# Flamingo cross-attention and experts on one core: maxima scores in pairs of heads, and float32 work moved behind the values

## The edit

The scores for the maxima are made in pairs of heads: each call of `scores` uses two 32-row tiles and two banks, and the two sets of banks alternate, so `row_max` takes two heads at a time and runs twice as often. The second pair of a block stands between its second transposed scores and its values. The VectorE-bound side tasks `heads_t`, `wo` and `logits`, in plain float32, move from the middle of the block to behind the values and the ScalarE-bound task; `max_t` stays in the middle, behind the first pair. The maxima are now formed one block earlier relative to their transpose. That transpose becomes a float32r matmul with a float32r identity. Left out below are the declaration and the first copy of that identity, and waits whose counts double with the number of pairs.

```diff
@@ -30,6 +30,7 @@
 KBUFS = 5
 UNITS = G * 8
 BLOCKS = UNITS // HG
+PAIRS = 2 * BLOCKS
 LEAD = 5
 HALVES = 2 * B
 UNITS_E = MT * 2
@@ -106,7 +108,7 @@
         mask_sum = sb("mask_sum", [P, 1])
         all_kept = sb("all_kept", [1, 1], I32)
         maxes = sb("maxes", [P, 2, QT, G, HG])
-        neg_m = sb("neg_m", [P, 2, QT, P])
+        neg_m = sb("neg_m", [P, 2, QT, P], F32R)
         out_g = sb("out_g", [P, G, NQ])
         dead = sb("dead", [P, 3, QT])
         inv = sb("inv", [P, 2, H])
@@ -142,7 +144,7 @@
         q_rows = nc.dram_tensor("q_rows", (2, H, R, NQ), F32, kind="Internal").ap()
 
         banks = ctx.enter_context(nc.psum_tensor("banks", [P, 8, CH], F32))
-        sc = banks[:, 0:4, :]
+        sc = [banks[:, 0:2, :], banks[:, 2:4, :]]
         st = [banks[:, n, :] for n in (4, 5, 6)]
         ov = banks[:, 7, 0:NQ]
         hid = [banks[:, 0:2, :], banks[:, 2:4, :]]
@@ -167,7 +169,9 @@
         ORDER = [("max_t", 0)]
         for k in range(B * BLOCKS):
             for_act, for_dve = passing(k // BLOCKS, k % BLOCKS)
-            ORDER += [("unit", HG * k), ("unit", HG * k + 1), for_dve, ("unit", HG * k + 2), ("unit", HG * k + 3), for_act]
+            is_max = for_dve is not None and for_dve[0] == "max_t"
+            ORDER += [("unit", HG * k), ("unit", HG * k + 1), for_dve if is_max else None, ("unit", HG * k + 2),
+                      ("unit", HG * k + 3), for_act, None if is_max else for_dve]
         ORDER = [item for item in ORDER if item]
         place = {item: n for n, item in enumerate(ORDER)}
 
@@ -721,23 +725,23 @@
 
             def row_max(s):
 
-                b, g, qt = s // BLOCKS, s % BLOCKS // 2, s % 2
-                if s % BLOCKS == 0 and b >= 2:
+                b, g, qt, i = s // PAIRS, s % PAIRS // 4, s % 4 // 2, 2 * (s % 2)
+                if s % PAIRS == 0 and b >= 2:
                     dve.wait_ge(xbo_ok, b - 1)
                 dve.wait_ge(sc_full, s + 1)
-                dve.tensor_reduce(maxes[:, b % 2, qt, g, :], sc, AX_X, ALU.max).then_inc(max_done, 1)
+                dve.tensor_reduce(maxes[:, b % 2, qt, g, i:i + 2], sc[s % 2], AX_X, ALU.max).then_inc(max_done, 1)
 
             def minus_max(m):
 
-                dve.wait_ge(max_done, 4 * (m + 1))
+                dve.wait_ge(max_done, 8 * (m + 1))
                 if m >= 2:
                     dve.wait_ge(mt_full, m - 1)
                 top = maxes[:, m // 2 % 2, :, 2 * (m % 2):2 * (m % 2) + 2, :]
                 col = neg_m[:, m % 2, :, :].rearrange("p q (i r) -> p q i r", r=R)[:, :, :, 0:4].rearrange(
                     "p q i (g s) -> p q g i s", s=2)
-                dve.tensor_scalar(col[:, :, :, :, 0].bitcast(F32R), top, -1.0, None, ALU.mult).then_inc(negm_hi, 1)
+                dve.tensor_scalar(col[:, :, :, :, 0], top, -1.0, None, ALU.mult).then_inc(negm_hi, 1)
                 dve.wait_ge(negm_hi, m + 1)
-                dve.tensor_tensor(col[:, :, :, :, 1], top, col[:, :, :, :, 0], ALU.add).then_inc(negm_ok, 1)
+                dve.tensor_tensor(col[:, :, :, :, 1], top, col[:, :, :, :, 0].bitcast(F32), ALU.add).then_inc(negm_ok, 1)
 
             def shift(m):
 
@@ -847,22 +852,26 @@
             dve.wait_ge(flag_full, 1)
             dve.tensor_scalar(all_kept[0:1, 0:1], banks[0:1, 7, 0:1], 0.0, None, ALU.is_equal).then_inc(flag_ok, 1)
             dve.wait_ge(minus_ok, 3)
-            for n in range(LEAD - 1):
-                row_max(n)
+            for s in range(2 * (LEAD - 1)):
+                row_max(s)
             minus_max(0)
             shift(0)
+            for s in range(2 * (LEAD - 1), 2 * LEAD):
+                row_max(s)
             for k in range(B * BLOCKS):
                 b, kk = k // BLOCKS, k % BLOCKS
-                n = k + LEAD - 1
+                task, at = passing(b, kk)[1] or ("", 0)
+                n = k + LEAD
                 if n < B * BLOCKS:
-                    row_max(n)
+                    row_max(2 * n)
+                if task == "max_t":
+                    shift(at)
+                if n < B * BLOCKS:
+                    row_max(2 * n + 1)
                     if n % 4 == 3:
                         minus_max(n // 4)
-                task, at = passing(b, kk)[1] or ("", 0)
                 if task.startswith("heads_t"):
                     normalise(at, int(task[-1]))
-                if task == "max_t":
-                    shift(at)
                 if task == "wo":
                     residual(at)
                     x1_statistics(at, 0)
@@ -1008,7 +1017,7 @@
             def transpose_max(m, bank):
                 pe.wait_ge(negm_ok, m + 1)
                 for q in range(QT):
-                    last = pe.transpose(bank[:, q * P:(q + 1) * P], neg_m[:, m % 2, q, :], ident[:, :])
+                    last = pe.matmul(bank[:, q * P:(q + 1) * P], neg_m[:, m % 2, q, :], ident_r[:, :], start=True, stop=True)
                 last.then_inc(mt_full, 1)
 
             def transpose_weights(half, out):
@@ -1023,21 +1032,22 @@
 
             def scores(s, masked):
 
-                b, g, qt = s // BLOCKS, s % BLOCKS // 2, s % 2
-                if qt == 0:
+                n = s // 4
+                b, g, qt, first = n // G, n % G, s % 4 // 2, 2 * (s % 2)
+                if s % 4 == 0:
                     if g == 0:
                         pe.wait_ge(ld_q[b % 2], 64 * (b // 2 + 1))
                         if masked:
                             pe.wait_ge(maskq_ok, b + 1)
-                    pe.wait_ge(ld_k[s // 2 % KBUFS], 64 * (s // 2 // KBUFS + 1))
-                wait(pe, max_done, s)
+                    pe.wait_ge(ld_k[n % KBUFS], 64 * (n // KBUFS + 1))
+                wait(pe, max_done, s - 1)
                 if masked:
-                    for i in range(HG):
-                        pe.matmul(sc[:, i, :], ident_b[:, :], maskq[:, b % 2, qt, :], start=True, stop=False)
-                for i in range(HG):
-                    tile = slice(R * i, R * (i + 1))
-                    last = pe.matmul(sc[:, i, :], q_stack[tile, b % 2, g, qt * P:(qt + 1) * P], k_pad[s // 2 % KBUFS][tile, i, :],
-                                     start=not masked, stop=True)
+                    for i in range(2):
+                        pe.matmul(sc[s % 2][:, i, :], ident_b[:, :], maskq[:, b % 2, qt, :], start=True, stop=False)
+                for i in range(2):
+                    tile = slice(R * (first + i), R * (first + i + 1))
+                    last = pe.matmul(sc[s % 2][:, i, :], q_stack[tile, b % 2, g, qt * P:(qt + 1) * P],
+                                     k_pad[n % KBUFS][tile, first + i, :], start=not masked, stop=True)
                 last.then_inc(sc_full, 1)
 
             def scores_t(u, masked):
@@ -1071,29 +1081,27 @@
                 last.then_inc(pv_done, 1)
 
             tasks = {"xn_t": transpose_xn, "k": project_k, "q": project_q, "v": project_v, "attn_t": transpose_attn,
-                     "x1_t": transpose_x1, "max_t": transpose_max, "wo": project_o, "logits": route}
+                     "x1_t": transpose_x1, "wo": project_o, "logits": route}
 
             def attention(masked):
-                for n in range(LEAD - 1):
-                    scores(n, masked)
+                for s in range(2 * (LEAD - 1)):
+                    scores(s, masked)
                 transpose_max(0, next_bank("max_t", 0))
-                scores(LEAD - 1, masked)
+                for s in range(2 * (LEAD - 1), 2 * LEAD):
+                    scores(s, masked)
                 for k in range(B * BLOCKS):
                     for_act, for_dve = passing(k // BLOCKS, k % BLOCKS)
+                    name, at = for_dve or ("", 0)
                     scores_t(HG * k, masked)
                     scores_t(HG * k + 1, masked)
-                    if for_dve:
-                        name, at = for_dve
-                        if for_dve == ("logits", 0):
-                            pe.wait_ge(ld_c, 64)
-                        if name.startswith("heads_t"):
-                            transpose_heads(at, int(name[-1]), next_bank(name, at))
-                        else:
-                            tasks[name](at, next_bank(name, at))
                     if k + LEAD < B * BLOCKS:
-                        scores(k + LEAD, masked)
+                        scores(2 * (k + LEAD), masked)
+                    if name == "max_t":
+                        transpose_max(at, next_bank(name, at))
                     scores_t(HG * k + 2, masked)
                     scores_t(HG * k + 3, masked)
+                    if k + LEAD < B * BLOCKS:
+                        scores(2 * (k + LEAD) + 1, masked)
                     if k % 2:
                         values(k // 2, 0)
                         values(k // 2, 1)
@@ -1102,7 +1110,13 @@
                         values(k // 2 - 1, 3)
                     if for_act:
                         tasks[for_act[0]](for_act[1], next_bank(*for_act))
-                pe.wait_ge(max_done, B * BLOCKS)
```

(17 more changed lines are left out.)

## What the kernel has to compute

```python
x = x + tanh(g_xattn[0]) * mha(layernorm(x), ctx, ctx, mask)   # x 8x256x128, ctx 8x512x128
# mha, 16 heads of 8: q, k, v = projections with biases
scores = einsum("bqhd,bkhd->bhqk", q, k) / sqrt(8)
attn = softmax(where(mask, scores, -inf))
# ... attn @ v, output projection
x = x + tanh(g_ffn[0]) * ffn(layernorm(x))
# ffn: softmax router over 16 experts, the best 4 weighted; expert: gelu(x @ w1 + b1) @ w2 + b2, 128 -> 256 -> 128
```

## Where the time went without the edit

| | |
|---|---|
| median of 3 runs | 504.19 us |
| the profiled execution | 505.53 us, span 503.4 us |
| busy, share of the span | TensorE 86%, its weight loads 60%, VectorE 76%, ScalarE 63%, GpSimd 34% |
| 100 to 160 us (attention): busy of 60 us | TensorE 55.86, VectorE 44.08, ScalarE 41.91; granted clock 1.00 |
| the chain that ended last, by engine | VectorE 45%, TensorE 41%, issue 7% |
| its largest lines in the attention | `row_max` (L728) 13%, transposed scores (L1055) 9%, values (L1069) 8%, `scores` (L1039) 5% |

### One profiled run, no edit

The page is one execution under the profiler, slowest core; times in us unless marked ns, Lnnn a source line. Parts: engine busy times, 40 slices in busy tenths (PEclk is TensorE's granted clock), DMA queues, the critical chain, the costliest instruction groups (busy, mean ns, idle before and its releaser), DMA issues.

```text
span 503.4 us, 8046 instructions
## 1 busy us (share of the span) xinstructions
PE 434.7 (86%) x2908; PEld 300.7 (60%) x2908; DVE 380.7 (76%) x460; ACT 319.2 (63%) x481; POOL 168.7 (34%) x267
## 2 busy tenths in 40 slices
PE   4328799899998999999898685699999999999994
PEld 2104465565555555656565454478777777777783
DVE  6278776867777776788772463849999999999985
ACT  2404676667776776767677265447777777777772
POOL 6311254426465263650413234202233322222200
PEclk9655999999999999999999598789999999999999
DMA  7696334534444362331200050042323232433202
GB/s 249 192 249 149 105 83 115 165 81 136 107 114 128 85 177 65 103 99 37 69 0 3 4 169 0 18 156 83 106 104 106 104 105 104 151 137 131 85 1 86
DMA packets 34472, 52.37 MB, mean 104 GB/s; under 512 B 9104, under 2 KB 20768, under 8 KB 32704
## 3 DMA queue, kind: packets, MB, share of 16 engines
q1 hardware_dynamic: 33040, 51.04, 33.2%
q10 hardware_dynamic: 1392, 0.80, 0.6%
HBM read 41.20 MB, written 11.40 MB: 104 GB/s over the span
## 4 chain that ended last, share of the span: by engine, by line
DVE 45%; PE 41%; issue 7%; ACT 3%; POOL 2%; DMA 1%; DVEq 1%; ACTq 0%; POOLq 0%
DVE k_pad L895 14%; DVE maxes L728 13%; DVE probs L891 9%; PE banks L1055 9%; PE banks L1069 8%; PE banks L1039 5%; PE banks L1150 4%; PE banks L977 2%; PE banks L970 2%; PE banks L1011 1%; PE banks L1137 1%; PE banks L1139 1%; PE banks L1138 1%; PE banks L989 1%; PE banks L966 1%
## 5 line engine op out<-in xcount | busy, mean ns | idle before, releaser
L565 ACT ACTIVATE probs<-banks 128x512 f32<-128x512 f32 x256 | 137.7, 598 | 66.8 <-PE banks L1055 65.8
L728 DVE TENSOR_REDUCE maxes<-banks 128x4 f32<-128x2048 f32 x64 | 146.3, 2286 | 23.2 <-PE banks L1039 23.1
L1055 PE MATMUL banks<-q_shift,k_pad 128*128 128x256 f32 x512 | 100.4, 319 | 6.2 <-DVE logits L771 6.1
L1150 PE MATMUL banks<-k_pad,w_hi 128*128 128x512 f32 x256 | 93.7, 408 | 9.8 <-DVE k_pad L895 9.0
L891 DVE TENSOR_TENSOR probs<-probs,v_one 128x1024 f32<-128x1024 f32 x64 | 81.2, 1269 | 18.0 <-ACT probs L635 8.1
L1055 PEld LDWEIGHTS banks<-q_shift,k_pad 128*128 128x128 f32 x512 | 72.5, 195 | 36.1 <-issue 17.9
L895 DVE TENSOR_TENSOR k_pad<-probs,k_pad 128x1024 fp32r<-128x1024 f32 x63 | 89.3, 1418 | 0.8 <-ACT k_pad L641 0.7
L635 ACT ACTIVATE probs<-banks,b 128x1024 f32<-128x1024 f32 x64 | 71.6, 1118 | 28.1 <-PE banks L1139 28.1
L641 ACT ACTIVATE k_pad<-probs 128x1024 fp32r<-128x1024 f32 x64 | 67.9, 1061 | 25.6 <-PE banks L1150 21.2
L1069 PE MATMUL banks<-probs,v_one 128*32 128x256 f32 x1024 | 70.2, 393 | 0.0
L1150 PEld LDWEIGHTS banks<-k_pad,w_hi 128*128 128x128 f32 x256 | 48.8, 190 | 26.8 <-DVE k_pad L895 14.3
(11 more groups left out here) (126 smaller groups left out, 412.9 us busy)
## 6 DMA issues: line engine op xcount, KB each, us to landing
v_one<-expert_weights SPq DMA_DIRECT2D x12, 1024.0 KB, 4.7
k_pad<-k_rows SPq DMA_DIRECT2D x128, 64.0 KB, 2.0
k_rows<-k_hi SPq DMA_DIRECT2D x16, 256.0 KB, 3.1
q_stack<-q_rows SPq DMA_DIRECT2D x32, 128.0 KB, 2.8
w_raw<-in_experts SPq DMA_DIRECT2D x16, 256.0 KB, 4.8
v_one<-expert_weights SPq DMA_DIRECT2D x8, 512.0 KB, 5.1
ctx_t<-in_ctx_t SPq DMA_DIRECT2D x8, 256.0 KB, 2.9
k_rows<-k_lo SPq DMA_DIRECT2D x8, 256.0 KB, 3.0
```

The costliest lines, as they stand in the source:

```text
L565: act.activation(probs[:, kt:kt + 2, i, :], bank_of("unit", u).rearrange("p (k q) -> p k q", k=2), ACT.Exp, scale=SCALE).then_inc(exp_done, 1)
L728: dve.tensor_reduce(maxes[:, b % 2, qt, g, :], sc, AX_X, ALU.max).then_inc(max_done, 1)
L1055: last = pe.matmul(bank[:, s * NQ:(s + 1) * NQ], k_pad[u // 8 % KBUFS][:, i, (kt + s) * P:(kt + s + 1) * P], q_shift[:, u // 16 % 2, g % 2 ...
L1150: last = pe.matmul(out, wt[:, n, w], gt[:, k % 2, g], start=False, stop=True, skip_group_check=True)
```

## Expected

TensorE was taken as almost full (55.86 of 60 us busy). Per batch, 1.6 us of waits plus 1.2 of grouping less 1.6 for pairs nets 1.2, near 10 us over eight; prologue some 2. Taken in part: 497 us, range 487 to 507.

## On the chip

New time over old: 1.026, so slower.

The changed kernel takes 517.47 us (514.98 to 521.09, 4 runs) against 504.50 us before in the same comparison: a ratio of 1.026, with a 95% interval of 1.022 to 1.030. It is 13 us slower; the forecast was 497 us, in a range of 487 to 507. The profiled execution took 514.98 us, the shortest of the four.

The account below looks back on a forecast made before the run.

Parts of the forecast that it names:

- 0.30 us for a pair: Scores for the maxima on TensorE: a pair of tiles holds it 0.30 us, against 0.43 us for four.
- the strongest way to the other side: Scores for the maxima: a pair costs the full 0.43 us, adding 3.4 us a batch; then about 509 us; slower overall 0.20.
- the extra cost: Scores for the maxima on TensorE: two pairs instead of four tiles add about 0.2 us a block, 1.6 us a batch.
- double-buffered scores and maxima one block earlier: TensorE's visible waits in attention, about 2 us a batch: two banks in turn and earlier maxima remove, say, 1.6 us.
- grouping float32 work behind the values: TensorE's side tasks in attention: 0.2 us saved for each of six, 1.2 us a batch.
- the 0.59 us: Four float32 transposes in mid-block hold up the next scores 0.59 us, against 0.19 us for two behind the values.
- new waits: Side tasks just before the next block's first scores share its three banks, so waits return; no size given.

## Review

### Why the prediction was wrong

**The main cause: a pair of heads costs TensorE as much as a set of four.** The change makes the scores for the maxima for two heads at a time instead of four, so TensorE enters its 32-row tiles twice as often. Each entry holds it for 0.43 us before the next matmul, with four tiles before the change and with two after it. Eight more entries add 8 times 0.43 = 3.44 us to a batch of eight blocks, on an engine that was already busy for 55.86 of 60 us; added up from the timelines, the entries of a batch hold TensorE for 3.49 us before and 6.89 us after. With scores and maxima back at four heads, and all else as changed, the kernel took 500.96 us instead of 517.47.

**Why a pair is not half of a set.** Issuing one matmul more in each pair, on a tile already in use, added 0.23 us a time, and halving the columns took away only 0.12 us of the 0.43. So about 0.23 us is the streaming of 512 columns, which two or four tiles share, and about 0.20 us is a fixed cost of going into the tiles and out again. The weight loads (PEld) of the changed kernel show a part of it:

```profile
141.82 0.18 PEld L1049 LDWEIGHTS banks<-k_pad,q_stack 32*128 32x128 f32 x2
142.25 0.54 PEld L1065 LDWEIGHTS banks<-q_shift,k_pad 128*128 128x128 f32 x4 [0.24 <-issue]
```

Behind a pair the weights of the next full-height matmuls begin to load only when these matmuls start, 0.24 us after the pair's own loads have ended. The third matmul on a tile in use had its weights loading 0.11 us after the pair started, 0.23 us ahead of its own start. The Trainium skill, page "TensorEngine Tiling (Array Packing)", section "Key Properties", says that a change of tiling mode drains TensorE; a fixed cost for each entry agrees with it. No run here separated the way in from the way out.

**The step that failed.** The prediction reckoned 0.30 us for a pair, since four tiles side by side should take little more than two. The premise was right and the conclusion false: what is shared by all tiles is not halved by using half of them. By the very row that gave 0.43 us for four tiles, a pair could have been put at 0.43 us too. That was named as the strongest way to the other side, with 509 us, and this price is what was paid: the extra cost came to 3.44 us a batch instead of 1.6. The kernel took 517.47 us and not 509, mainly because the 509 still counted on savings from the moved float32 tasks, which cost time instead.

**The waits did go.** The prediction expected 1.6 us a batch from double-buffered scores and maxima one block earlier. Before the change TensorE's waits from 100 to 220 us were these (us in total, times, longest), about 2 us a batch:

```profile
PE banks L1039 <- DVE maxes L728: 2.6, 4, 0.7
PE banks L1011 <- DVE neg_m L740: 2.5, 7, 0.6
PE banks L977 <- ACT k_all L549: 1.2, 4, 0.3
PE banks L989 <- ACT x_t L584: 1.1, 4, 0.3
```

With the pairs alone, side tasks back in mid-block, the same view shows none, and a batch took 31.60 us against 30.60 before: of the 3.44 us added, 2.44 came back. Some 2.0 of these are the waits. By the starts in the timelines, the side tasks and the maxima's transposes held TensorE 0.7 us less behind a pair than ahead of the set of four, and the transposed scores 0.3 us more. That run took 511.69 us, still 1.5% slower than before: removing every visible wait did not pay for the entries.

**Moving the float32 tasks cost instead of saving.** The prediction expected 1.2 us a batch from grouping float32 work behind the values, 0.2 us for each of six side tasks. Only four tasks a batch move (two transposes of the heads' outputs, the output projection and the router's logits); the maxima's two transposes stay in mid-block. Measured with the pairs in place, the move cost 0.83 us a batch (32.43 against 31.60). The four float32 transposes hold TensorE for 0.41 us in mid-block between a pair and the transposed scores, and 0.35 us when they stand behind a projection, so little was to be saved; the 0.59 us that the prediction took as their cost belonged to their old place ahead of the scores. Behind a projection they are not even cheaper: the two projections ahead of them held TensorE for 0.96 and 0.54 us, against 0.56 and 0.35 us where transposed scores came next. The transposed scores took 0.3 us less in turn, and what is left of the 0.83 us is mainly a new wait. Timeline of the changed kernel:

```profile
149.22 0.70 PE L971 MATMUL banks<-xn_t,wqkvo 128*128 128x256 f32 x2
...
149.76 0.60 PE L986 MATMUL banks<-ident,out_g 128*128 128x128 f32 x4
...
150.46 0.38 ACT L577 ACTIVATE out_g<-banks 128x256 f32<-128x256 f32 x1 [1.71 <-PE banks L986]
...
150.74 0.47 ACT L548 ACTIVATE q_all<-banks,cols 128x256 f32<-128x256 f32 x1
...
151.26 0.50 PE L1065 MATMUL banks<-q_shift,k_pad 128*128 128x256 f32 x2 [0.66 <-ACT q_all L548]
```

ScalarE may not overwrite the heads' outputs (L577) before their second transpose (L986) has read them. That transpose now comes at the end of its block, so ScalarE idles for 1.71 us, empties the bank of the queries' projection (L548) late, and TensorE's next transposed scores, which need that bank, wait 0.66 us. It happens once a batch. With the tasks back in mid-block this wait is gone; with four heads at a time and the tasks behind the values it is there. The prediction had said that side tasks just ahead of the next block would bring new waits, but gave them no size.

**The sum.** 30.60 us before, plus 3.44 for the entries, less 2.44 of waits and cheaper side tasks, plus 0.83 for the moved tasks, is 32.43 us. As these are differences of runs, the check is the run with four heads at a time: 32.43 less 3.44, plus 0.8 for the wait for the maxima that returns there, is 29.8, and 29.85 was measured. Over eight batches 1.83 us would make 14.6; 13.0 was measured end to end, and 9.5 between the spans of the two profiled executions (512.9 and 503.4 us), in which the prologue was 2.8 us shorter and the granted clock early in the kernel differed.

### What to carry to other kernels

Before splitting a group of matmuls that share the array by row tiles, read how long the group holds TensorE until the next matmul: here that time was paid at each entry, by two tiles as by four, so keep the tiles full and enter them seldom. On an engine that is over 90% busy, price a change that trades waits for double buffering in that engine's time first; here, with the pairs alone, every visible wait vanished and the kernel was still slower. When a task moves later, look also for what may not be overwritten until it has run.

### What the runs showed that was not expected

A second matmul on the same 32-row tile, which loads its weights again, added about 0.23 us for 512 columns and no second fixed cost, while a pair of tiles entered afresh costs 0.43 us. The order that was slow with pairs (517.47 us) is a little faster than the kernel before with four tiles at a time (0.9935, interval 0.990 to 0.997), although it keeps the same new wait of 0.66 us.
